# Two-layer graph network: adjacency checks moved behind layer one, pairs as 100 by 100, column totals between passes

## What was changed

- The first 768 columns of adjT tiles 0 and 1 are read first, their other columns after tile 2. ScalarE takes over the high halves of x for tiles 1 to 5 from VectorE.
- Tiles 0, 1, 9 and 10 are not checked while layer one runs. They are read a second time when it is done, into the part of the x halves that is free by then, and checked on ScalarE: two ahead of the sums of squares of x, two behind the conversion of W.
- The pairs lie as 100 by 100 instead of 125 by 80. Their low bits are computed on VectorE in four integer operations behind layer one's casts instead of in eight on GpSimd at the start, and stored after all adjT tiles are issued.
- The column sums for the degrees move into the seventh block of layer one.
- The filter runs in 25 pieces of 400 columns, placed by single matmuls of layer two rather than pairs of them, and each piece's column totals (four one-column matmuls) are taken two pieces later, ahead of the next hit, in place of all at the end.
- The steps of the correction sit later among the blocks of layer two's second group (AT), and a fourth output tile is computed ahead of the wait for v.

```diff
-UC = 500
+FP, FC = 100, 100
+assert FP * FC == E
+UC = 400
 UN = E // UC
-OC = 2500
+OBJECTS = [(0, 2400), (2400, 4800), (4800, 7200), (7200, E)]
+CHUNK = [sum(j * UC >= e1 for _, e1 in OBJECTS) for j in range(UN)]
 WARM = 9
 CATCH_UP = 6
-CLOSE_UP = (3, 5)
-FILTER_AT = [7 + (6 * j) // 5 for j in range(UN)]
-SUMS_AT = 31
-AT = [5, 9, 12, 27, 29, 33, 47, 55]
+CLOSE_UP = (3, 5, 7)
+FILTER_AT = [20 + (3 * j) // 2 for j in range(UN)]
+SUMS_AT = 59
+AT = [14, 18, 21, 36, 38, 42, 55, 62]
...
+NB = 6
+REREAD = [0, 1, 10, 9]
+CHECKED = [2, 3, 4, 5, 6, 7, 8]
+ACT_HIGH = range(6)
+DEGREES = 5
...
+        again = [x_agg[:, KT * D // 2 + k * N:KT * D // 2 + (k + 1) * N] for k in range(2)]
...
-            sp.dma_start(pc_i, pairs_c).then_inc(pairs_c_in, 16)
-            for k in range(KT):
+            def rows_of_x(k):
                 for r0, r1 in pieces(k):
                     sp.dma_start(x32[r0:r1, k, :], x[k * P + r0:k * P + r1, :]).then_inc(x_in[k % XIN], 16)
+
+            def tile(k, c0, c1, done):
+                for r0, r1 in pieces(k):
+                    sp.dma_start(adj32[k % STAGES][r0:r1, c0:c1], adjT[k * P + r0:k * P + r1, c0:c1]).then_inc(done, 16)
+
+            rows_of_x(0)
+            for n, (c0, c1) in enumerate(FIRST):
+                tile(0, c0, c1, adj_first_in[n])
+            rows_of_x(1)
+            tile(1, 0, G1 * P, adj_first_in[2])
+            for k in range(2, KT):
+                rows_of_x(k)
                 if k >= STAGES:
-                    sp.wait_ge(a16_ok, k - STAGES + 1)
-                    sp.wait_ge(adj_checked, k - STAGES + 1)
-                if k == 0:
-                    for n, (c0, c1) in enumerate(FIRST):
-                        sp.dma_start(adj32[0][:, c0:c1], adjT[0:P, c0:c1]).then_inc(adj_first_in[n], 16)
-                    sp.dma_start(adj32[0][:, G1 * P:N], adjT[0:P, G1 * P:N]).then_inc(adj_in[0], 16)
-                    sp.dma_start(pair_i[:, :], pairs.rearrange("(p c) t -> p (c t)", p=EP)).then_inc(pairs_in, 16)
-                else:
-                    for r0, r1 in pieces(k):
-                        sp.dma_start(adj32[k % STAGES][r0:r1, :],
-                                     adjT[k * P + r0:k * P + r1, :]).then_inc(adj_in[k % STAGES], 16)
+                    sp.wait_ge(a16_ok, max(k - 2, 4))
                 if k == STAGES:
-                    sp.wait_ge(low_ok, 1)
-                    sp.dma_start(low_bits.rearrange("t (c p) -> c t p", p=EP),
-                                 pc_low.rearrange("c (t p) -> c t p", p=EP)).then_inc(low_out, 16)
+                    sp.wait_ge(a16_first, len(FIRST))
+                if k - STAGES in CHECKED:
+                    sp.wait_ge(adj_checked, CHECKED.index(k - STAGES) + 1)
+                tile(k, 0, N, adj_in[k % STAGES])
+                if k == 2:
+                    tile(1, G1 * P, N, adj_in[1])
+                    tile(0, G1 * P, N, adj_in[0])
+                if k == 6:
+                    sp.dma_start(pc_i, pairs_c).then_inc(pairs_c_in, 16)
+            sp.dma_start(pair_i[:, :], pairs.rearrange("(p c) t -> p (c t)", p=FP)).then_inc(pairs_in, 16)
             sp.dma_start(bits16[:, :, :], bits.rearrange("p (q n) -> p q n", n=P)).then_inc(pairs_in, 16)
             sp.dma_start(c32[:, :], const32).then_inc(const_in, 16)
+            sp.wait_ge(low_ok, 1)
...
+            sp.wait_ge(l0_ps, KT)
+            for n, k in enumerate(REREAD):
+                if n >= 2:
+                    sp.wait_ge(adj_checked, len(CHECKED) + n - 1)
+                for r0, r1 in pieces(k):
+                    sp.dma_start(again[n % 2][r0:r1, :], adjT[k * P + r0:k * P + r1, :]).then_inc(adj_in[k % STAGES], 16)
             sp.wait_ge(hit_ok, UN)
...
-            pool.wait_ge(pairs_c_in, 16)
-            link(g.tensor_copy(pc_f, pc_i))
-            link(g.tensor_scalar(pc_hi, pc_f, 0.0, float(N), ALU.is_lt, ALU.mult))
-            link(g.tensor_tensor(pc_f, pc_f, pc_hi, ALU.add))
-            link(g.tensor_scalar(pc_f, pc_f, 0.0, float(N - 1), ALU.max, ALU.min))
-            link(g.tensor_scalar(pc_hi, pc_f, 1.0 / P, 0.5 / P - 0.5, ALU.mult, ALU.add))
-            link(g.tensor_scalar(pc_hi, pc_hi, MAGIC, None, ALU.add))
-            link(g.tensor_scalar(pc_hi, pc_hi, MAGIC, -float(P), ALU.subtract, ALU.mult))
-            g.tensor_tensor(pc_low, pc_f, pc_hi, ALU.add).then_inc(low_ok, 1)
...
-            def check_adj(k):
+            def check_adj(k, source, done):
 
                 r = krows(k)
-                act.wait_ge(adj_in[k % STAGES], adj_count(k))
-                if k:
-                    act.wait_ge(adj_checked, k)
-                link(s.activation(square[0:r, :], adj32[k % STAGES][0:r, :], ACT.Square, bias=half[0:r, :]))
+                if done:
+                    act.wait_ge(adj_checked, done)
+                link(s.activation(square[0:r, :], source[0:r, :], ACT.Square, bias=half[0:r, :]))
                 s.activation(square[0:r, :], square[0:r, :], ACT.Square, bias=quarter[0:r, :],
                              accum_out=adj_off[0:r, k:k + 1]).then_inc(adj_checked, 1)
 
-
-            for k in range(KT):
-                check_adj(k)
+            for k in range(1, 4):
+                high_x(k)
+            for n, k in enumerate(CHECKED):
+                act.wait_ge(adj_in[k % STAGES], adj_count(k))
+                check_adj(k, adj32[k % STAGES], n)
+                if 4 <= k + 2 < ACT_HIGH.stop:
+                    high_x(k + 2)
...
-            act.wait_ge(adj_checked, KT)
+            def again_checked(n):
+                act.wait_ge(adj_in[REREAD[n] % STAGES], again_count(n))
+                check_adj(REREAD[n], again[n % 2], len(CHECKED) + n)
+
+            act.wait_ge(l0_ps, KT)
+            again_checked(0)
+            again_checked(1)
+            act.wait_ge(adj_checked, len(CHECKED) + 2)
             act.wait_ge(x_hi, KT)
...
+            for n in range(2, len(REREAD)):
+                again_checked(n)
+            act.wait_ge(adj_checked, KT)
...
+            def cast(k, c0, c1):
                 r = krows(k)
-                if k >= 1:
+                v.tensor_copy(a16[0:r, k, c0:c1], adj32[k % STAGES][0:r, c0:c1]).then_inc(a16_ok, 1)
+
+            low_x(1)
+            dve.wait_ge(adj_first_in[2], 16)
+            cast(1, 0, G1 * P)
+            for k in range(2, KT):
+                if k not in ACT_HIGH:
                     high_x(k)
-                if k >= 2:
-                    sum_adj(k - 1)
-                if k >= 1:
-                    low_x(k)
+                low_x(k)
                 dve.wait_ge(adj_in[k % STAGES], adj_count(k))
-                c0 = G1 * P if k == 0 else 0
-                v.tensor_copy(a16[0:r, k, c0:N], adj32[k % STAGES][0:r, c0:N]).then_inc(a16_ok, 1)
+                cast(k, 0, N)
+                if k == 2:
+                    dve.wait_ge(adj_in[1], adj_count(1))
+                    cast(1, G1 * P, N)
+                    dve.wait_ge(adj_in[0], adj_count(0))
+                    cast(0, G1 * P, N)
+                else:
+                    sum_adj(k - 2)
+            sum_adj(KT - 2)
             sum_adj(KT - 1)
+
+            dve.wait_ge(pairs_c_in, 16)
+            link(v.tensor_scalar(pc_t, pc_i, 0.0, float(N), ALU.is_lt, ALU.mult))
+            link(v.tensor_tensor(pc_i, pc_i, pc_t, ALU.add))
+            link(v.tensor_tensor(pc_i, pc_i, ones7[0:FC, :].to_broadcast([FC, 2 * FP]), ALU.bitwise_and))
+            v.tensor_copy(pc_low, pc_i).then_inc(low_ok, 1)
...
-                link(v.tensor_copy(union_i[:, :], psum[0:EP, 2, 0:EC]))
+                by_pass = union_i[:, :].rearrange("p (j q) -> p j q", q=UC // FP)
+                for d in range(2):
+                    n = (UN + 1 - d) // 2
+                    did.did(v.tensor_copy(by_pass[:, d::2, :], psum[0:FP, 2 + d, UC:UC + n * UC // FP]
+                                          .rearrange("p (j q) -> p j q", q=UC // FP)))
+                did.wait(dve)
...
+            def degrees():
+                pe.wait_ge(ones_ok, 2)
+                pe.wait_ge(sum_ok, KT - 1)
+                for i in range(KT):
+                    last = mm(psum[0:krows(i), DEG_BANK, i:i + 1], a_sum[:, i * P:i * P + krows(i)], ones1[:, 0:1],
+                              start=True, stop=True)
+                last.then_inc(deg_ps, 1)
...
-                pe.wait_ge(a16_ok, k + 1)
+                pe.wait_ge(a16_ok, k if k <= 2 else k + 2)
...
+                    if i == G1 and k == DEGREES:
+                        degrees()
                     last = layer_one(i, k)
...
                 if j >= 2:
-                    pe.wait_ge(hit_ok, j - 1)
+                    union(j - 2)
                 mm(psum[:, 2 + j % 2, 0:UC], hash16, one_obj[:, j * UC:(j + 1) * UC],
                    start=True, stop=True).then_inc(hit_ps, 1)
 
-            def union(first, end):
-
-                pe.wait_ge(hit_ok, end * EP // UC)
-                for c in range(first, end):
```

(161 more changed lines are left out.)

26 lines of the change are left out of this document (14 added, 12 removed).

## The program it belongs to

```python
q = (x[sub] @ Wq.T + bq).reshape(-1, 8, 64)
k = (x[obj] @ Wk.T + bk).reshape(-1, 8, 64)
scores = zeros((8, n, n)).at[:, sub, obj].set(((q * k).sum(-1) / 8).T)
scores = where(adj == 0, -inf, scores)
scores = scores.at[:, di, di].set(1e-07)
x2 = layernorm(x + (softmax(scores, axis=2).sum(0) / 8) @ x)
out = layernorm(x2 + relu((adj @ x2) @ W.T + b))
```

## Baseline

| | |
|---|---|
| Time, median of 3 runs | 184.55 us (183.88 to 188.57) |
| The profiled execution's own time | 184.76 us |
| Its span | 183.0 us |
| TensorE matmuls busy | 170.9 us (93%) |
| VectorE busy | 120.3 us (66%) |
| ScalarE busy | 98.7 us (54%) |
| GpSimd busy | 56.6 us (31%) |
| Mean granted TensorE clock | 0.976 |
| Read from and written to HBM | 21.15 MB, 5.61 MB |
| Layer-one matmuls (L1495) | 242, 53.9 us, 383 ns each |
| Layer-two matmuls (L1551) | 264, 58.2 us, 367 ns each |

### Profiler output for the unedited kernel

How to read it: one execution, slowest core, us unless ns; L and a number is a source line. 1 busy time by engine, 2 the same in 40 slices (tenths; PEclk the granted TensorE clock), 3 DMA queues, 4 the chain that set the end, 5 groups by cost and what they waited for, 6 DMA issues and landing times.

```text
span 183.0 us, 2646 instructions
## 1 busy us (share of the span) xinstructions
PE 170.9 (93%) x915; PEld 85.9 (47%) x915; DVE 120.3 (66%) x317; ACT 98.7 (54%) x160; POOL 56.6 (31%) x67
## 2 busy tenths in 40 slices
PE   7959999999999979999999899999999999999960
PEld 2224444444544423459455444795455444444450
DVE  1489997769759999880910858313678514789681
ACT  4799999996936579994000511103412143568731
POOL 4910000002552538850478207000000007537500
PEclk9999999999999999998599999999999999999997
DMA  5999998924999438308401104500000000114333
GB/s 166 306 410 410 403 329 257 338 57 104 316 381 343 163 136 245 108 5 288 175 1 1 1 0 142 188 0 0 0 0 4 0 0 0 63 57 174 115 116 100
DMA packets 13109, 26.98 MB, mean 147 GB/s; under 512 B 3948, under 2 KB 4409, under 8 KB 13092
## 3 DMA queue, kind: packets, MB, share of 16 engines
q1 hardware_dynamic: 12452, 25.27, 40.1%
q0 software_dynamic: 640, 1.50, 3.6%
HBM read 21.15 MB, written 5.61 MB: 146 GB/s over the span
## 4 chain that ended last, share of the span: by engine, by line
PE 54%; DVE 17%; DMA 12%; ACT 10%; issue 3%; SPq 2%; DVEq 0%; ACTq 0%
PE f_psum L1551 21%; PE f_psum L1677 14%; DMA f_stage<-in_adjT 7%; DMA zrows<-f_z 6%; ACT f_square L997 4%; ACT f_square L996 4%; PE f_psum L1645 4%; DVE f_st L1258 3%; PE f_psum L1495 3%; PE f_psum L1584 3%; DVE f_z L1284 3%; DVE f_scratch L1224 2%; PE f_psum L1577 2%; DVE f_x_agg L1310 2%; PE f_psum L1704 1%
## 5 line engine op out<-in xcount | busy, mean ns | idle before, releaser
L1551 PE MATMUL f_psum<-f_a,f_x 128*128 128x512 f16 (+3 forms) x264 | 58.2, 367 | 0.0
L1495 PE MATMUL f_psum<-f_x_agg,f_a 128*128 128x512 f16 (+3 forms) x242 | 53.9, 383 | 2.7 <-DVE f_a L1198 2.7
L1495 PEld LDWEIGHTS f_psum<-f_x_agg,f_a 128*128 128x128 f16 (+3 forms) x242 | 23.8, 100 | 32.2 <-DVE f_a L1198 4.1
L1551 PEld LDWEIGHTS f_psum<-f_a,f_x 128*128 128x128 f16 (+1 forms) x264 | 26.0, 101 | 25.3 <-issue 3.1
L969 POOL TENSOR_TENSOR f_x<-f_x,f_scratch 128x512 f32<-128x512 f32 (+1 forms) x11 | 13.9, 1269 | 45.0 <-ACT f_scratch L1107 45.0
L1677 PE MATMUL f_psum<-f_w,f_x_agg 128*128 128x512 f16 x120 | 27.5, 379 | 0.0
L920 POOL TENSOR_TENSOR f_x<-f_x 128x512 f16<-128x512 f32 (+1 forms) x11 | 12.7, 1158 | 47.7 <-ACT f_x L1021 47.7
L1054 ACT ACTIVATE f_x_agg<-f_psum 128x512 f16<-128x512 f32 (+1 forms) x12 | 6.0, 552 | 26.2 <-PE f_psum L1551 26.2
L1677 PEld LDWEIGHTS f_psum<-f_w,f_x_agg 128*128 128x128 f16 x120 | 11.7, 98 | 13.8
L996 ACT ACTIVATE f_square<-f_stage,f_half 128x1354 f32<-128x1354 f32 (+1 forms) x11 | 15.7, 1425 | 1.5 <-DMA f_stage<-in_adjT 0.7
L997 ACT ACTIVATE f_square<-f_square,f_quarter 128x1354 f32<-128x1354 f32 (+1 forms) x11 | 15.7, 1426 | 0.4
(11 more groups left out here) (239 smaller groups left out, 199.4 us busy)
## 6 DMA issues: line engine op xcount, KB each, us to landing
f_stage<-in_adjT SPq DMA_DIRECT2D x9, 677.0 KB, 6.2
zrows<-f_z SPq DMA_DIRECT2D x10, 257.5 KB, 3.8
f_x<-in_x SPq DMA_DIRECT2D x10, 256.0 KB, 6.2
out<-f_stage SPq DMA_DIRECT2D x10, 256.0 KB, 2.0
f_scratch<-low_bits SPq DMA_DIRECT2D x4, 625.0 KB, 7.1
f_stage<-low_bits SPq DMA_DIRECT2D x4, 625.0 KB, 7.4
f_shared<-in_wT SPq DMA_DIRECT2D x1, 1024.0 KB, 5.9
f_stage<-in_wqT SPq DMA_DIRECT2D x1, 1024.0 KB, 5.4
```

The costliest lines, as they stand in the source:

```text
L1495: last = mm(psum[0:m, L0_BANK[i], :], a16[0:r, k, i * P:i * P + m], x16[0:r, h, k, :], start=(k == 0 and h == 0), stop=(k == KT - 1 and h ...
L1551: last = mm(psum[:, A_BANK[n % 6], 0:w], x216[0:r, h, k, t * P:(t + 1) * P], a16[0:r, k, c0:c0 + w], start=(k == 0 and h == 0), stop=(k == ...
```

## Forecast, written ahead of the run

TensorE was taken to set the end nearly everywhere, through its waits, clock and work. Start 1.5 + column totals' clock 3.0 + hits 0.7 - ScalarE 0.7 = 4.5 us less, giving 180.0 us, between 176.5 and 183.5.

## Timing with the edit

Change in run time: +5.8%.

The changed kernel is slower: 195.95 us median of 4 runs (195.00 to 199.04) against 185.51 us (183.88 to 188.57, now 4 runs) for the kernel before, a ratio of 1.058 with a 95% interval of 1.044 to 1.072. The profiled execution took 195.36 us, its span is 193.6 us, and its mean granted clock 0.967 (before: 0.976). Some executions of every kernel here, three of the four of the last experiment among them, are disturbed and take a few us longer, and the ratios leave them out.

A forecast was written before the change was run, and what follows sets the result against it.

The forecast's parts named there:

- ScalarE's term: Four checks, 12.3 us, move into 15.83 us idle before the first aggregate copy; maybe 1 us late, 0.7 us subtracted.
- The prediction's opposite case: Strongest way to no change: re-checks and late low bits delay hits and aggregate copies, 4 us back, 184 us; within 2% 0.36.
- late low bits: Part of the no-change case: with the re-checks they hold up hits and aggregate copies, together giving back 4 us.
- The clock: Column totals on TensorE: about 3.3 us lost to lowered clock; between large matmuls it should hold, 3.0 us gained.
- The hits: TensorE stands idle 1.1 us in the stretch of the filter's hits; 0.7 us of gain counted.
- The start: Reading 768 columns of tiles 0 and 1 first starts tile 1 some 2.3 us earlier; 1.5 us gain counted.
- The correction and the output tiles: Less slack behind the edge correction, within the 0.7 us subtracted for ScalarE; the fourth output tile moves no bound.

The follow-up runs named there:

- the last experiment: The changed kernel, second read and its checks kept, with only the filter's hits 14 single matmuls later: 198.83 us (194.83 to 199.62) on another chip, no ratio.

## Review

### Why the prediction was wrong

The prediction said 180.0 us (176.5 to 183.5), faster; the kernel took 195.95 us, slower by a ratio of 1.058 (1.044 to 1.072). It took TensorE to set the end nearly everywhere, so that only its waits, its clock and its work count; here ScalarE came to set it.

The main cause is the second read of four adjT tiles and its checks on ScalarE. With the read and the checks left out the kernel took 187.63 us instead of 195.95, 4.4 of the 5.8 per cent. ScalarE reaches its first copy of the aggregate (the sums of layer two's first group) at 108.35 us instead of 100.36; TensorE, done with that group at 104.96 us, stands idle 4.76 us and then runs at half clock for some 3 us, 1.4 us lost. These two make 6.2 of the 8.3 us that leaving out the read gave back; most of the rest is a half clock in the filter that was shorter in that trace (1.7 us lost instead of 3.4), and why it was is open. Point by point:

- **ScalarE's term, the step that failed most.** The prediction set four checks, 12.3 us, against 15.83 us of idle time, found room for them but for 1 us, and charged 0.7 us. The work was sized rightly (12.1 us in the trace), though with the copy wanted some 5 us sooner it is 1.5 us too long for 15.83, not 1. Left out was that a check needs data: the read is issued at 76.02 us, behind W, a constant and four small loads whose issuing takes 3.8 us, and ScalarE waited 7.43 us for it. Also left out was that ScalarE gets there 4.1 us later, since z, the blocks of layer one on VectorE, ends later. 4.1 + 7.4 + 12.1 = 23.6 us, 7.8 more than the 15.83 there were, and the copy is 8.0 us late. With only the first two reads issued ahead of W the wait was 2.11 us and the kernel took 190.10 us. The prediction's opposite case had named this mechanism, and 4 us for it. It named late low bits beside it; they were not tried alone, and the first hit's wait (2.16 us) is put down to z.
- **The clock.** Expected were 3.0 us back, since totals between large matmuls would not pull it down. That part held, as far as the traces go: the granted clock is 1.00 through the groups of totals from 79 us on, the 25 groups take about 0.2 us of TensorE each, some 5 us in all as in one piece before, and with the read left out and the hits 14 matmuls later it was 0.990 over the whole execution (0.976 before). But in the changed kernel TensorE waits 2.16 and 1.10 us at 67 to 72 us, and the clock is at half from 71.5 to 78.3 us: some 3.4 us, as much as before. The gain was spent again by a new wait. The Trainium skill, page "TensorE: Matmul & The Clock Gate", section "HAM oscillation — how this bites in real kernels", describes waits between bursts of matmuls that cost twice, by the wait and by the slow clock behind it; the traces agree, with 0.50 granted behind the waits at 67 to 72 us and behind that of 4.76 us.
- **The hits.** Expected were 0.7 us back from 1.1 us of idling. Instead the first hit came 4.1 us later. The prediction didn't look at the degree sums, which moved five row tiles into the seventh block, behind 10 more matmuls of some 0.22 us: VectorE waits 1.30 us for them, its first z starts at 41.50 us instead of 38.63, its last at 68.65 instead of 64.53, and the first hit waits for that last one. Moving the hits 14 single matmuls on took that wait away and, without the second read, 3.1 us (187.63 to 184.57). With the read kept it took away nothing that can be seen (194.83 us at its fastest, 195.00 with the hits in place), as TensorE then waited 9.94 us for ScalarE in the trace of a run of 198.46 us. Whether the degree sums delay the last z was not shown: with the read left out and the sums put first again the time stayed at 187.54 us, but in that trace a tile of adjT came late (2.17 us of waiting) and hid what they cost.
- **The start.** Expected were 1.5 us. Tile 1 did begin earlier, but layer two starts 0.7 us later than before. TensorE's waits in layer one only moved: 2.92 us in sum (1.06, 0.19, 0.62, 0.15, 0.90) against 2.68 (2.32, 0.36). The trace shows why the end gained nothing. Tile 9 can be read only when tile 5 is checked; ScalarE, now also busy with the high halves of x, waits 3.34 us for the x rows of tile 3 ahead of its first check, starts it at 12.81 us, and the fourth ends when the read of tile 9 goes out, at 25.67 us, against 25.46 us before. Two checks fewer ahead of that read, started later, end at the same time. This was read from the traces, not tried.
- **The correction and the output tiles.** Expected was a little slack lost, part of the 0.7 us, and nothing from the fourth output tile. Between the start of layer two's second group and the end, TensorE's waits for the correction are 1.69 us (0.18, 0.23, 0.41, 0.87) against 0.71 before (0.53, 0.18), and from the transposes of the correction to the end of the span it takes 41.3 us instead of 40.7. Neither the later steps nor the fourth tile was tried alone.

So even without the second read and with the hits 14 matmuls later the kernel only matches the one before (184.57 us, 0.999, 0.993 to 1.005). By its trace it starts layer two 1.6 us later (63.74 us), needs 35.6 us from there to the first copy of the aggregate instead of 38.2, 2.6 us less and near the 3.0 that the clock was to give, so it is 1.0 us ahead there (99.34 us), and 0.1 us at the transposes of the correction (142.15 us); the end gives that back (span 183.4 us, 183.0 before).

### What to carry to other kernels

Work moved into an engine's idle time needs three sums, not one: when the engine gets there, when the data gets there (what is issued ahead of it, and what stands ahead of it in the queue), and how long the work is. Here the last alone fitted. Then ask whose wait follows: a few microseconds of it on TensorE cost again as half clock, and where another engine sets the next start, nothing saved on TensorE ahead of it arrives.

### What the runs showed of the hardware

- The clock fell to half in two ways. In the kernel before it fell while TensorE was busy all the time, in 80 one-column matmuls (1.00 from 84 to 85 us, 0.67 in the next, 0.50 until 92). In the changed kernel it fell behind waits of 2.16 and 1.10 us with 1.1 us of matmuls between them.
- Nearly the same waits (1.72 and 1.09 us) in the kernel without the second read gave a shorter slow stretch: 0.50 for 2 us, 0.63 and 0.66 in the microseconds at either side. With waits of 0.53 and 1.09 us at the same two places the clock stayed at 1.00. The price of such a wait is not fixed by its length alone, as far as these traces show.
- Behind the longest wait, 9.94 us, the clock stayed at 0.50 through 117 us, 5.6 us after the matmuls had started again.
- Issuing is not free. Six loads kept the sync engine busy for 3.8 us (72.19 to 76.02 us), and a tile of 677 KB was first used 6.4 us after its issue behind them, 4.9 us after it when issued ahead of them.
